# Layer 2's shift spread over the rows by a stream shuffle on VectorE, in place of bf16 matmuls on TensorE

### What does this kernel compute?

```
h = einsum('bdc,cid->bci', x, W1) + b1          # x [512, 512, 64], W1 [64, 128, 512]
h = relu((h - m1) * (g1 * rsqrt(v1 + 1e-5)) + be1)
y = einsum('bci,cdi->bcd', h, W2) + b2          # W2 [64, 512, 128]
y = (y - m2) * (g2 * rsqrt(v2 + 1e-5)) + be2
out = sigmoid(transpose(y, (0, 2, 1)))          # out [512, 512, 64], float32
```

### Which lines change?

The matmuls that spread layer 2's shift, the selecting matrix, the three bf16 parts and the DRAM copy of the spread shift go away. The shift, [128, 256] in float32, is stored to DRAM once. Before chunks 0 and 2 of each half 32 rows of 512 numbers are loaded into each of the four quarters of the partitions (four DMAs of 64 KB). For each group VectorE runs one `stream_shuffle` whose mask names the same lane 32 times: all 32 partitions of a quarter get that lane's 512 numbers, written in the order in which `shifts` is read. Chunk 0's 16 shuffles run in both tiles of the last chunk of phase 1, one behind every second add, now in both halves; those of the later chunks stand where the copies stood. The turned weights use two PSUM banks throughout.

```diff
-            def spread_shifts(half, k, g, banks):
-                if type(k) is not int or spreads(half, k, g) > len(banks):
-                    pe.wait_ge(spread_copied, spreads(half, k, g - len(banks)))
-                for n in range(GC // 2):
-                    pair = g * GC // 2 + n
-                    mm = nc.tensor.matmul(banks[g % len(banks)][:, n * 2 * P:(n + 1) * 2 * P],
-                                          ones_at[:, pair:pair + 1].to_broadcast([R2, P]),
-                                          t2p[:, :, bass.ts(k, P)], start=True, stop=True)
-                mm.then_inc(spread_made, 1)
...
                     def next_of_phase2(g):
-                        if g == 0:
-                            pe.wait_ge(spread_copied, spreads(half, k, LAST_G))
-                        prep(half, 1, k + 1, g, prep_bank2)
-                        spread_shifts(half, k + 1, g, spread_bank2)
+                        prep(half, 1, k + 1, g, prep_bank)
...
-            def copy_shifts(half, k, g, banks):
-                dve.wait_ge(spread_made, spreads(half, k, g))
...
-                nc.vector.tensor_copy(shifts[:, :, g * GC:(g + 1) * GC],
-                                      banks[g % len(banks)][:, :].rearrange("p (c d) -> p d c", c=GC)
-                                      ).then_inc(spread_copied, 1)
+            def spread_shifts(half, k, g):
+                if g == 0:
+                    dve.wait_ge(rows_loaded, row_loads(half, k))
+                    if half > 0 and k == 0:
+                        for p in range(PIECES):
+                            dve.wait_ge(last_stored[p], 16 * half)
+                nc.vector.stream_shuffle(shifts[:, :, g * GC:(g + 1) * GC],
+                                         shift_rows[:, :].rearrange("p (c d) -> p d c", c=GC),
+                                         [k % 2 * GROUPS + g] * lanes).then_inc(spread_copied, 1)
...
                 for t in range(TILES):
                     for g in range(GROUPS):
                         add_group(half, LAST_J, t, g, so_far(t, g))
-                        if t == LAST_T and half == 0:
-                            copy_shifts(half, 0, g, spread_bank1)
+                        if g % 2 == 1:
+                            spread_shifts(half, 0, (t * GROUPS + g) // 2)
...
+            def load_rows(half, pair):
+                if half + pair == 0:
+                    sp.wait_ge(rows_kept, 16)
+                else:
+                    sp.wait_ge(spread_copied, spreads(half, 2 * pair - 1, LAST_G))
+                rows = kept_rows.rearrange("(row two) e -> row (two e)", two=2)[bass.ts(pair, lanes), :]
+                for quad in range(QUADS):
+                    sp.dma_start(shift_rows[bass.ts(quad, lanes), :], rows).then_inc(rows_loaded, 16)
...
                     for p in range(PIECES):
                         load_x(half, j + 1, LAST_T, p)
-                    if half > 0 and j == 1:
-                        n = P * C // PIECES
-                        for p in range(PIECES):
-                            sp.wait_ge(last_stored[p], 16 * half)
-                            sp.dma_start(spread[:, p * n:(p + 1) * n],
-                                         kept_shifts[:, p * n:(p + 1) * n].to_broadcast([P, n])
-                                         ).then_inc(shifts_loaded, 16)
+                    if half == 0 and j == 1:
+                        sp.wait_ge(bn2_worked, 1)
+                        sp.dma_start(kept_rows[:, :], prm2[0]).then_inc(rows_kept, 16)
+                    if j == 2:
+                        load_rows(half, 0)
```

More of the change, by code:

```diff
@@ L20, in squeeze_expand_gate_kernel @@
 def squeeze_expand_gate_kernel(nc, x, W1, b1, g1, be1, m1, v1, W2, b2, g2, be2, m2, v2, out):
-    fp32, bf16 = mybir.dt.float32, mybir.dt.bfloat16
+    fp32 = mybir.dt.float32
     ALU = mybir.AluOpType
@@ L47, in squeeze_expand_gate_kernel @@
     PAIRS = C // 2
-    PARTS = 3
+    QUADS = 4
     MM_BANKS = 4
@@ L84, in squeeze_expand_gate_kernel @@
         kept_w = nc.dram_tensor("kept_w", [P, len(KEPT) * C * P], fp32, kind="Internal").ap()
-        kept_shifts = nc.dram_tensor("kept_shifts", [1, P * C], fp32, kind="Internal").ap()
-        ones_at = sb("ones_at", [PARTS * PAIRS, PAIRS], bf16)
+        kept_rows = nc.dram_tensor("kept_rows", [P, 2 * P], fp32, kind="Internal").ap()
+        lanes = P // QUADS
+        assert lanes == 2 * GROUPS and CHUNKS == 4
+        shift_rows = sb("shift_rows", [P, BANK])
         s1t = sb("s1t", [P, C])
@@ L89, in squeeze_expand_gate_kernel @@
         s2t = sb("s2t", [P, CHUNKS, PAIRS, 2])
-        t2p = sb("t2p", [PARTS * PAIRS, 2, D], bf16)
-        R1, R2 = C, PARTS * PAIRS
+        R1 = C
         E2 = 2 * P
@@ L98, in squeeze_expand_gate_kernel @@
         prm2 = [spread[:, k * E2:(k + 1) * E2] for k in range(7)]
-        part_bf = [spread[:, k * E2:k * E2 + E2 // 2].bitcast(bf16) for k in range(7, 7 + PARTS)]
         scale1, shift1, scale2 = prm1[1], prm1[0], prm2[1]
@@ L105, in squeeze_expand_gate_kernel @@
         turn_bank = psum[4:6]
-        prep_bank1, spread_bank1 = [psum[6]], [psum[7]]
-        prep_bank2, spread_bank2 = [psum[6], psum[4]], [psum[7], psum[5]]
-        prep_bank0 = [psum[6], psum[7]]
+        prep_bank = [psum[6], psum[7]]
         scale2_bank = psum[7]
@@ L130, in squeeze_expand_gate_kernel @@
         prep_copied = sem("prep_copied")
-        spread_made = sem("spread_made")
         spread_copied = sem("spread_copied")
@@ L134, in squeeze_expand_gate_kernel @@
         kept_loaded = [sem(f"kept_loaded{p}") for p in range(PIECES)]
-        shifts_kept = sem("shifts_kept")
-        shifts_loaded = sem("shifts_loaded")
+        rows_kept = sem("rows_kept")
+        rows_loaded = sem("rows_loaded")
         group_made = sem("group_made")
@@ L225, in spreads, with row_loads @@
         def spreads(half, j, g):
-            return GROUPS * j + (N_ITEMS - GROUPS) * half + g + 1
+            return GROUPS * j + N_ITEMS * half + g + 1
+        def row_loads(half, k):
+            return 16 * QUADS * (CHUNKS * half // 2 + k // 2 + 1)
         layer1, layer2 = (b1, g1, be1, m1, v1), (b2, g2, be2, m2, v2)
@@ L321, in _ @@
                         load_lots(half, 1, k, 0, LOTS)
-                for k in range(2, CHUNKS):
-                    load_lots(half, 1, k, 0, LOTS)
+                load_lots(half, 1, 2, 0, RAW + MORE)
+                load_rows(half, 1)
+                load_lots(half, 1, 2, RAW + MORE, LOTS)
+                load_lots(half, 1, 3, 0, LOTS)
                 if half < HALVES - 1:
@@ L474, in _ @@
             for g in range(LEAD[0]):
-                prep(0, 0, 0, g, prep_bank0)
+                prep(0, 0, 0, g, prep_bank)
             for half in range(HALVES):
@@ L480, in squeeze_chunk @@
                     squeeze_tile(half, j, LAST_T, lambda: turn(half, j + 1, 0, 0),
-                                 (lambda g: prep(half, 0, j + 1, g, prep_bank1))
+                                 (lambda g: prep(half, 0, j + 1, g, prep_bank))
                                  if not is_loaded(half, 0, j + 1) else nothing)
@@ L485, in rest_of_first @@
                     if LEAD[half] <= g + AHEAD < GROUPS:
-                        prep(half, 0, 0, g + AHEAD, prep_bank0)
+                        prep(half, 0, 0, g + AHEAD, prep_bank)
                 if half == 0:
@@ L496, in _ @@
                     pe.wait_ge(bn2_worked, 1)
+                    pe.wait_ge(prep_copied, items(0, 0, LAST_J, LAST_G))
                     for two in range(2):
@@ L505, in first_of_phase2 @@
                     if not is_loaded(half, 1, 0):
[L506 to L510, removed]
+                        prep(half, 1, 0, g, prep_bank)
                 squeeze_tile(half, LAST_J, LAST_T, nothing, first_of_phase2)
@@ L525, in first_of_next_half @@
                     if half < HALVES - 1 and g < LEAD[half + 1]:
-                        prep(half + 1, 0, 0, g, prep_bank2)
+                        prep(half + 1, 0, 0, g, prep_bank)
                     if half < HALVES - 1 and g == LAST_G:
-                        pe.wait_ge(prep_copied, items(half + 1, 0, 0, LEAD[half + 1] - 1))
-                        pe.wait_ge(spread_copied, spreads(half, LAST_J, LAST_G))
                         turn(half + 1, 0, 0, 0)
@@ L613, in output_chunk @@
             def output_chunk(half, k, between):
[L615 to L619, removed]
+                output_tile(half, k, 0, nothing)
                 store(half, k, 0, 0)
@@ L634, in _ @@
             for g in range(LEAD[0]):
-                copy_prep(0, 0, 0, g, prep_bank0)
+                copy_prep(0, 0, 0, g, prep_bank)
             for half in range(HALVES):
@@ L645, in next_of_phase1 @@
                             act.wait_ge(group_made, products(half, 0, j, LAST_T, g))
-                            copy_prep(half, 0, j + 1, g, prep_bank1)
+                            copy_prep(half, 0, j + 1, g, prep_bank)
```

(26 more changed lines are left out.)

### What did one profiled run look like?

How to read it: one execution, slowest core, us unless ns; L and a number is a source line. 1 busy time by engine, 2 the same in 40 slices (tenths; PEclk the granted TensorE clock), 3 DMA queues, 4 the chain that set the end, 5 groups by cost and what they waited for, 6 DMA issues and landing times.

```text
span 721.5 us, 15133 instructions
## 1 busy us (share of the span) xinstructions
PE 688.2 (95%) x6116; PEld 679.8 (94%) x6116; DVE 492.2 (68%) x704; ACT 417.3 (58%) x612; POOL 408.1 (57%) x318
## 2 busy tenths in 40 slices
PE   2999999999999999999999999899999999999992
PEld 2999999999998999999998999899999999999992
DVE  2569997785566787888866555455554788787872
ACT  1556556456777676666664544344477666666662
POOL 1677787787897344262406786888888525261000
PEclk9999999999999999999999999999999999999997
DMA  9999998998867598998799889879894499898387
GB/s 321 277 297 322 371 343 306 359 360 318 272 247 256 197 351 296 354 342 296 283 407 374 329 304 421 317 292 422 354 347 135 159 326 353 281 349 298 159 331 297
DMA packets 125527, 224.13 MB, mean 311 GB/s; under 512 B 4561, under 2 KB 104465, under 8 KB 104465
## 3 DMA queue, kind: packets, MB, share of 16 engines
q1 hardware_dynamic: 113696, 139.15, 57.4%
q10 hardware_dynamic: 11762, 84.02, 29.0%
HBM read 139.23 MB, written 83.92 MB: 309 GB/s over the span
## 4 chain that ended last, share of the span: by engine, by line
PE 83%; DMA 8%; DVE 3%; SPq 2%; ACT 1%; POOL 1%; issue 0%; ACTq 0%
PE bank L460 30%; PE bank L446 27%; PE bank L397 13%; PE bank L413 11%; DMA raw<-L_rec_W 5%; DMA slot<-r_x 4%; PE bank L423 3%; DVE raw L728 2%; DVE h L719 1%; SPq L238 1%; SPq L271 0%; ACT h L581 0%; POOL raw L345 0%; SPq L259 0%; DVE t2p L838 0%
## 5 line engine op out<-in xcount | busy, mean ns | idle before, releaser
L446 PE MATMUL bank<-turned,wt 128*128 128x128 f32 x2048 | 272.9, 276 | 2.2 <-ACT turned L549 1.5
L446 PEld LDWEIGHTS bank<-turned,wt 128*128 128x128 f32 x2048 | 250.1, 193 | 4.6 <-ACT turned L549 3.6
L357 POOL COPY packed<-slot 128x512 f32<-128x512 f32 x168 | 195.7, 1169 | 93.8 <-PE bank L397 46.0
L460 PE MATMUL bank<-wt,h 128*128 128x128 f32 x2048 | 245.8, 275 | 0.0
L460 PEld LDWEIGHTS bank<-wt,h 128*128 128x128 f32 x2048 | 236.8, 192 | 1.4
L549 ACT ACTIVATE turned<-bank 128x512 f32<-128x512 f32 x256 | 152.2, 595 | 113.3 <-PE bank L397 113.2
L719 DVE TENSOR_TENSOR h<-bank,h 128x512 f32<-128x512 f32 x192 | 132.0, 691 | 107.5 <-PE bank L446 106.7
L770 DVE TENSOR_TENSOR slot<-bank,spread 128x512 f32<-128x512 f32 x224 | 154.9, 692 | 51.6 <-PE bank L460 49.9
L559 ACT ACTIVATE wt<-bank 128x512 f32<-128x512 f32 x192 | 114.5, 597 | 118.9 <-PE bank L413 111.2
L587 ACT ACTIVATE slot<-slot 128x1024 f32<-128x1024 f32 x112 | 115.3, 1052 | 43.7 <-DVE slot L770 43.7
L345 POOL TENSOR_TENSOR raw<-raw,s2t 128x1024 f32<-128x1024 f32 x40 | 75.6, 1904 | 83.8 <-DMA raw<-L_rec_W 83.7
(11 more groups left out here) (59 smaller groups left out, 269.9 us busy)
## 6 DMA issues: line engine op xcount, KB each, us to landing
slot<-r_x SPq DMA_DIRECT2D x64, 1024.0 KB, 10.5
out<-slot ACTq DMA_DIRECT2D x56, 1024.0 KB, 7.3
raw<-L_rec_W SPq DMA_DIRECT2D x68, 512.0 KB, 8.0
kept_w<-wt ACTq DMA_DIRECT2D x16, 1024.0 KB, 7.2
wt<-kept_w SPq DMA_DIRECT2D x16, 1024.0 KB, 5.0
out<-spread ACTq DMA_DIRECT2D x8, 1024.0 KB, 7.5
spread<-L_rec_W SPq DMA_DIRECT2D x12, 512.0 KB, 11.5
turned<-L_rec_W SPq DMA_DIRECT2D x8, 512.0 KB, 8.6
```

What stands on the lines that cost most here:

```text
L357: nc.gpsimd.tensor_copy(packed_of(half, j, t, g)[:, :, :], x_tile(half, t)[:, :, g * GC:(g + 1) * GC].rearrange("p d c -> p c d")).then_in ...
L446: mm = nc.tensor.matmul(mm_bank[g % MM_BANKS][:, c * P:(c + 1) * P], wt_c[:, g * GC + c, :], turned[g % 2][:, c, :], start=True, stop=True)
L460: mm = nc.tensor.matmul(mm_bank[g % MM_BANKS][:, c * P:(c + 1) * P], h[:, g * GC + c, t * P:(t + 1) * P], wt_c[:, g * GC + c, :], start=Tr ...
```

### How long did it take before?

| | |
|---|---|
| median of 3 runs | 723.83 us (722.5 to 727.05) |
| profiled execution | 723.28 us, span 721.5 us |
| TensorE busy | 688.2 us (95%) |
| VectorE busy | 492.2 us (68%) |
| ScalarE busy | 417.3 us (58%) |
| GpSimd busy | 408.1 us (57%) |
| DMA | 224.13 MB, mean 311 GB/s |
| TensorE clock granted, mean | 0.993 |

### Faster or slower?

New time over old: 1.0205, so slower.

The changed kernel takes 739.39 us (median of 4 runs, 738.0 to 740.63) against 723.62 us before: a ratio of 1.0205, 95% interval 1.0183 to 1.0228. It is slower, by some 2%. The profiled execution took 738.46 us with a span of 736.7 us, against 721.5 us before; the mean granted clock fell from 0.993 to 0.980.

The account below looks back on a forecast made before the run. TensorE was taken to bound the kernel where the change acts; 723.8 us less 22 for the spreading matmuls plus 2 given back made about 704, or 700 with less return; predicted 703 us, range 696 to 714.

Parts of the forecast that it names:

- queue behind a tile of x and may hold VectorE up: Chunk 0's shift rows wait behind x loads; 2 us allowed for this together with loads and stores meeting a shorter chunk.
- I take 0.6 to 0.75 us: Assumed price of one VectorE shuffle, giving VectorE 1.3 to 1.45 us a group beside TensorE's 1.35.
- forecast at 1.35 us: Second tiles: a TensorE group falls from 1.55 to about 1.35 us without its two spreading matmuls.
- a chunk was to fall by 3.3 us: Phase 2: a chunk, 39.09 us before, gets shorter by some 3.3 us.
- hidden as argued: VectorE's lag over a second tile's 16 groups, at most 1.6 us, fits the four banks; the next first tile recovers it.
- the 136 matmul rows of a first tile: First tile of a phase-2 chunk: TensorE needs 15.19 / 16 = 0.95 us a group against VectorE's 0.69.
- seven second tiles: Tiles whose groups each lose two spreading matmuls, 224 in all, every one lying on the chain.
- the 22 us that the prediction took off: Saving from removing 224 spreading matmuls: 3% of the 721.5 us chain, 0.10 us each.
- The rival that the prediction named: Shuffles of 1.3 us, VectorE 2.0 us a group, six chunks losing about 4 us each: some 748 us; slower given 0.07.

### Why was the prediction wrong?

The forecast was 703 us in a range of 696 to 714; the kernel took 739.39 us. Two causes, one for the loss and one for the gain that did not come. With the rows of the shift loaded earlier the kernel took 725.04 us, and with that and shuffles that read in order 704.27 us (one run): of the 36.4 us between forecast and result the late rows are 14.4 us and the price of a shuffle 20.8 us.

**The main cause of the loss: the rows of the shift come 13 us late in half 1.** The prediction saw that these rows "queue behind a tile of x and may hold VectorE up", and put 2 us on this and on all other loads and stores together. For half 0 that was enough: VectorE waits 3.2 us there and TensorE loses about 1 us (three groups take 5.0 us in place of 4.0). In half 1 the same queue carries the loads of kept weights ahead of them; each of these waits for products of the chunk in work, so the x loads and the rows behind them are issued only at the end of that chunk. VectorE waited 12.9 us, and TensorE, whose four banks were full, 9.6 us. Then TensorE ran at a granted clock of 0.50 (1.2 GHz) for some 5 us: two groups took 5.1 us in place of 2.7, 2.4 us lost. That is 9.6 + 2.4 = 12.0 of the 736.7 - 721.5 = 15.2 us that the span grew. That the wait is the cause is shown: with nothing changed but the rows loaded one chunk earlier in half 1, the kernel took 725.04 us, level with before (ratio 1.002, 0.9994 to 1.0045).

The other 3 us are about what two stretches of phase 2 cost, at a granted clock of 0.89 and 0.88, where runs of matmuls that take 11.85 us elsewhere took 13.48 us, 1.6 us more each. They are not shown to come from the late rows. The first, at 352.24 us, lies ahead of the wait, and both follow a stop of TensorE of 1.45 us behind VectorE's adds. The run with the rows earlier has the same stops, and there the run of matmuls at 353.34 us took 11.85 us. Why the clock fell in one execution and not in the other stays open.

The three windows of the changed kernel that show the clock (columns: stretch, its length, busy time of PE, its weight loads, VectorE, ScalarE and GpSimd with the number of instructions, granted clock, DMA share, GB/s):

```profile
536.00:542.00 6.00, 3.56 (x17) 3.59 (x18) 5.32 (x11) 2.17 (x4) 0.60 (x1) 0.50 1.20 288
...
352.00:367.00 15.00, 14.76 (x118) 14.79 (x119) 10.89 (x17) 8.35 (x8) 0.17 (x1) 0.89 1.01 395
618.00:632.00 14.00, 13.88 (x110) 13.91 (x111) 10.34 (x16) 7.76 (x8) 3.96 (x3) 0.88 0.76 307
```

**The step that failed for the gain: "I take 0.6 to 0.75 us" for a shuffle.** It was argued from the copy that moves the same 512 numbers with the same strided write, at 0.68 us. But a shuffle that reads SBUF with a stride of 128 numbers (512 bytes) from one to the next took 1.08 us. VectorE then needed 1.60 us a group of four channels beside TensorE's 1.33 us, a lag of 16 x 0.27 = 4.3 us in a tile of 16 groups, which the banks hid only in part. In the waits of the changed kernel (us in total, times, longest) TensorE stands 14.3 us behind phase 2's adds:

```profile
PE bank L459 <- DVE slot L757: 14.3, 18, 1.5
```

A chunk stayed at 39.03 us (39.09 before). With the rows loaded earlier and the shuffles reading in order (so that the shift is taken in the wrong order) a shuffle took 0.74 us, a chunk 35.57 us and the kernel 704.27 us (one run); with half the numbers in each shuffle of chunks 1 to 3 (so that half of their shift is left out), 0.75 us and 704.77 us (ratio 0.9746, 0.9707 to 0.9786). It was neither the place nor the stride alone: with a plain copy in the shuffle's place, which also reads SBUF with this stride, a copy took 0.7 us where GpSimd was idle. Why the shuffle pays for the stride and the copy does not is open. The Trainium skill, "Advanced Engine Details and Errata", Memory Cachelines, says that SBUF is read by lines of 16 bytes and that a new line at each access is penalized. The shuffles agree in direction, 1.08 against 0.74 us, the copy does not; that lines are the reason is not shown.

**What was right.** TensorE's group without the spreading matmuls was forecast at 1.35 us and is 1.33 us; a chunk was to fall by 3.3 us and fell by 39.09 - 35.57 = 3.5 us once VectorE was fast enough. The lag at 0.74 us was hidden as argued: in that run TensorE waited 0.2 us in all for phase 2's adds. The forecast of 703 us is what the kernel does with both causes away (704.27 us).

**Smaller errors.** The prediction took the 136 matmul rows of a first tile for 16 groups; at 8 rows a group they are 17, so 0.89 us each and not 0.95. It changes nothing in the sum. And of the seven second tiles that it lets the change shorten, the one in half 0's last chunk of phase 1 gave nothing. TensorE's group there took 205.56 - 203.57 = 1.99 us before, but GpSimd, which scales a lot of weights (1.9 us) and packs two groups (1.1 us each) for every two groups, is as slow. This is TensorE's timeline of that stretch before, and GpSimd's in the changed kernel:

```profile
203.57 1.06 PE L446 MATMUL bank<-turned,wt 128*128 128x128 f32 x8
...
205.56 1.06 PE L446 MATMUL bank<-turned,wt 128*128 128x128 f32 x8
```

```profile
198.69 1.90 POOL L355 TENSOR_TENSOR raw<-raw,s2t 128x1024 f32<-128x1024 f32 x1
200.54 1.11 POOL L367 COPY packed<-slot 128x512 f32<-128x512 f32 x1
201.56 1.12 POOL L367 COPY packed_third<-slot 128x512 f32<-128x512 f32 x1
202.62 1.93 POOL L355 TENSOR_TENSOR raw<-raw,s2t 128x1024 f32<-128x1024 f32 x1
```

Two groups take 202.62 - 198.69 = 3.93 us there, 1.97 us each. Phase 2 of half 0 began at 232.68 us before, 231.86 us with the change and 233.62 us with the shuffles reading in order: taking matmuls out of that tile bought next to nothing. The six chunks of phase 2 alone, at 3.5 us each, make 21 of the 22 us that the prediction took off.

**The rival that the prediction named** had a shuffle of 1.3 us and six chunks slower by 4 us each, for 748 us. The time came near it, but not by that way: at 1.08 us the chunks were no slower than before, and the loss was the late rows.

### What carries over to other kernels?

Price an operation that no row shows with its own access pattern, and not by another operation with the same pattern: a shuffle of 512 numbers took 1.08 us read with a stride and 0.74 us read in order, where a copy with the stride took 0.7 us, and that decided which engine set the pace. Follow a new load back through its queue in every stage that issues it, for an in-order queue gives it the latest wait of everything ahead of it; here a small load stood behind waits of half 1 that half 0 does not have. And count a saving of the busiest engine only as far as the next engine in that stage: in one tile here TensorE took 1.99 us a group and GpSimd 1.97.

### What did the runs show of the hardware beyond that?

A VectorE copy from SBUF to SBUF and GpSimd's tensor operations held each other up: in phase 2 a copy of 0.7 us took 1.6 to 2.3 us when it started behind a scaling on GpSimd, and the scaling took up to 2.5 us instead of 1.9. A shuffle beside the same scaling did not: 1.10 us at 255.38 us, while GpSimd scaled from 254.74 us on for 1.90 us. The Trainium skill, "SBUF — State Buffer", Who interferes with whom, says that VectorE and GpSimd share one pair of ports, and that where a VectorE instruction in a two-port mode meets one of GpSimd, whichever is issued first holds the pair for its whole instruction. The trace agrees with it for the copy, by these numbers; that the copy ran in such a mode is not shown.

A strided shuffle has an estimated 0.41 us that do not go by its size (from 0.75 us for 256 numbers and 1.09 us for 512). The load of the lane mask that precedes each shuffle stands in the records with a median of 14 ns, and the shuffle starts at the same time.
